# Two of five unit results taken a few slots later, and the first image loaded through another queue

**Profile.** How to read it: one execution, slowest core, us unless ns; L and a number is a source line. 1 busy time by engine, 2 the same in 40 slices (tenths; PEclk the granted TensorE clock), 3 DMA queues, 4 the chain that set the end, 5 groups by cost and what they waited for, 6 DMA issues and landing times.

```text
span 2712.5 us, 41333 instructions
## 1 busy us (share of the span) xinstructions
PE 2672.7 (99%) x15476; PEld 2248.5 (83%) x15476; DVE 1972.4 (73%) x2842; ACT 1782.2 (66%) x3147; POOL 1072.0 (40%) x840
## 2 busy tenths in 40 slices
PE   7999999999999999999999999999999999999999
PEld 5888888888888888888888888888888888888887
DVE  4986877858778686776867768677686776867854
ACT  5875766757667576675756657576675766757843
POOL 3343343434434434344433444343443333433342
PEclk9999999999999999999999999999999999999999
DMA  2210202102021120211212111021210102001000
GB/s 57 36 17 20 33 16 43 19 18 34 15 45 18 28 25 15 45 18 27 24 23 38 18 28 24 21 40 16 30 31 21 32 16 43 17 20 32 11 28 24
DMA packets 102647, 72.15 MB, mean 27 GB/s; under 512 B 75824, under 2 KB 77872, under 8 KB 102448
## 3 DMA queue, kind: packets, MB, share of 16 engines
q1 hardware_dynamic: 102448, 69.51, 14.5%
HBM read 52.44 MB, written 17.04 MB: 26 GB/s over the span
## 4 chain that ended last, share of the span: by engine, by line
PE 86%; DVE 9%; ACT 3%; issue 1%; POOL 0%; DMA 0%; SPq 0%; another core or an unknown queue 0%; DVEq 0%; ACTq 0%; POOLq 0%
PE ring L519 45%; PE acc L519 13%; PE tbank L709 13%; PE acc L742 7%; PE acc L740 7%; DVE pt_lo L933 4%; DVE negmax L1068 2%; ACT pt_hi L775 1%; DVE o_f L1055 1%; DVE x_stage L936 1%; ACT probs L784 1%; ACT o_f L881 1%; ACT q_st L775 0%; DMA o_f<-in_x_dram 0%; DVE spread L1028 0%
## 5 line engine op out<-in xcount | busy, mean ns | idle before, releaser
L775 ACT ACTIVATE pt_hi<-tbank 128x512 fp32r<-128x512 f32 x1280 | 701.2, 596 | 669.3 <-PE tbank L709 660.8
L933 DVE TENSOR_TENSOR pt_lo<-tbank,pt_hi 128x512 fp32r<-128x512 f32 x1280 | 822.2, 684 | 280.5 <-ACT pt_hi L775 270.9
L1068 DVE TENSOR_REDUCE negmax<-ring 128x1 f32<-128x1024 f32 x640 | 776.1, 1213 | 138.2 <-PE ring L519 137.7
L784 ACT ACTIVATE probs<-ring,negmax 128x1024 f32<-128x1024 f32 x640 | 717.0, 1120 | 56.8 <-DVE negmax L1068 51.9
L709 PEld LDWEIGHTS tbank<-ident_word,probs_word 128*128 128x128 f32 x5120 | 502.0, 139 | 111.4 <-DVE pt_lo L933 30.6
L709 PE MATMUL tbank<-ident_word,probs_word 128*128 128x128 f32 x5120 | 520.6, 243 | 8.9 <-DVE pt_lo L933 5.4
L519 PE MATMUL ring<-k_hh,q_st 128*128 128x512 f32 x1024 | 428.3, 418 | 4.4 <-POOL q_st L1194 2.2
L1156 POOL TENSOR_TENSOR probs<-probs,rden 128x1024 f32<-128x1024 f32 x128 | 242.5, 1896 | 439.3 <-DVE rden L1082 439.3
L742 PE MATMUL acc<-pt_lo,v_st 128*128 128x512 f32 x1024 | 402.0, 393 | 0.0
L519 PE MATMUL ring<-k_ll,q_st 128*128 128x512 f32 x1024 | 402.0, 393 | 0.0
L740 PE MATMUL acc<-pt_hi,v_st 128*128 128x512 f32 x1024 | 401.1, 392 | 0.0
(11 more groups left out here) (177 smaller groups left out, 4126.2 us busy)
## 6 DMA issues: line engine op xcount, KB each, us to landing
x_stage<-in_x_dram SPq DMA_DIRECT2D x31, 512.0 KB, 3.9
resid<-in_x_dram SPq DMA_DIRECT2D x30, 512.0 KB
out_dram<-resid SPq DMA_DIRECT2D x60, 256.0 KB, 2.3
rden_row<-rden_rows SPq DMA_DIRECT2D x64, 128.0 KB, 3.9
rden_rows<-rden SPq DMA_DIRECT2D x256, 1.0 KB
v_lo<-rden_rows SPq DMA_DIRECT2D x32, 128.0 KB, 4.9
q_st<-rden_rows SPq DMA_DIRECT2D x32, 128.0 KB, 4.3
resid_last<-in_x_dram SPq DMA_DIRECT2D x2, 512.0 KB
```

Source lines behind the costliest of these rows:

```text
L775: return nc.scalar.activation(dst, src, ACT.Identity, **kw)
L784: nc.scalar.activation(probs[:, b, :], ring[ring_buffer(tile)][:, :], ACT.Exp, bias=negmax[:, b:b + 1], accum_out=den[:, b:b + 1]).then_in ...
L933: return nc.vector.tensor_tensor(dst, src, hi.bitcast(F32), ALU.subtract)
L1068: nc.vector.tensor_reduce(negmax[:, b:b + 1], ring[ring_buffer(tile)][:, :], axis=AX.X, op=ALU.max, negate=True).then_inc(max_done, 1)
```

**Timings so far.**

| | before |
|---|---|
| time, median of 3 runs | 2714.05 us (2713.9 to 2715.03) |
| the profiled execution's own time | 2714.18 us |
| its span | 2712.5 us |
| TensorE busy | 2672.7 us (99%) |
| VectorE busy | 1972.4 us (73%) |
| ScalarE busy | 1782.2 us (66%) |
| GpSimd busy | 1072.0 us (40%) |
| share of the chain that ended last | PE 86%, DVE 9%, ACT 3%, issue 1% |
| TensorE's granted clock | 1.0 of full speed |

**Reference program.**

```python
# layer 0
xt = x.reshape(B, C, H * W).transpose(0, 2, 1)
qkv = (xt @ Wp.T + bp).reshape(B, -1, 4, 3 * 64)
q, k, v = jnp.split(qkv, 3, axis=-1)
attn = softmax(jnp.einsum('bihd,bjhd->bijh', q, k) * 64 ** -0.5, axis=2)
res = jnp.einsum('bijh,bjhd->bihd', attn, v).reshape(B, -1, 256)
x = (res @ Wo.T + bo + xt).transpose(0, 2, 1).reshape(B, C, H, W)
# layer 1
h = group_norm(x, norm_w, norm_b)            # 8 groups
q, k, v = jnp.split(jnp.einsum('oc,bchw->bohw', qkv_w, h), 3, axis=1)
attn = softmax(jnp.einsum('bnc,bcm->bnm', q, k) * 256 ** -0.5, axis=-1)
out = jnp.einsum('bnm,bmc->bnc', attn, v)    # tokens x channels
return x + jnp.einsum('oc,bc..->bo..', proj_w, out) + proj_b
```

**Modification.** Units that end in slot 5 of an image are taken by ScalarE, VectorE and GpSimd in slot 7, those that end in slot 21 in slot 24; this holds for the 15 images that have a start in the list. TensorE's own order is unchanged. The two loads of the first image, which stood in SyncE's queue behind six loads of the first layer's weights, are issued by ScalarE before its first instruction.

```diff
+LATER = {5: 7, 21: 24}
...
-    return slots
-SLOTS = make_slots()
+    late = {start + a: start + b for start in starts for a, b in LATER.items()}
+    return slots, late, {b: a for a, b in late.items()}
+SLOTS, LATE, TAKEN = make_slots()
...
+def taken(s):
+
+    assert s not in TAKEN or not finished(s)
+    return finished(TAKEN[s]) if s in TAKEN else None if s in LATE else finished(s)
...
-            for cc in range(CC):
-                sp.dma_start((x_stage[:, :], o_f[:, 1, :])[cc], x_t[0, cc]).then_inc(x_loaded, 16)
             sp.dma_start(raw_wo, Wo.rearrange("(a p) c -> p a c", p=P)).then_inc(w_loaded, 16)
...
+            for cc in range(CC):
+                act.dma_start((x_stage[:, :], o_f[:, 1, :])[cc], x_t[0, cc]).then_inc(x_loaded, 16)
             act.wait_ge(const_made, 3)
...
-                if finished(s):
-                    take_lower(finished(s))
+                if taken(s):
+                    take_lower(taken(s))
...
-                u, then = finished(s), value_tile(s + 1) if s + 1 < len(SLOTS) else None
+                u, then = taken(s), value_tile(s + 1) if s + 1 < len(SLOTS) else None
...
-                u = finished(s)
+                u = taken(s)
                 if u and u[0] == "H":
```

More of the change, by code:

```diff
@@ L191, in some @@
     return [x] if x else []
-H_DONE = [u for u in over_slots(lambda s: some(finished(s))) if u[0] == "H"]
+H_DONE = [u for u in over_slots(lambda s: some(taken(s))) if u[0] == "H"]
 SOFTMAX = over_slots(lambda s: some(softmax_tile(s)))
@@ L212 @@
     "acc_lower": H_DONE,
-    "acc_done": over_slots(lambda s: some(finished(s))),
+    "acc_done": over_slots(lambda s: some(taken(s))),
     "half_full": [f for f in fills_in_order() if f[0] in HALVED],
```

**Forecast.** TensorE was taken to bind where the change acts, with VectorE almost as full. From 2714.0 us, 9.6 us for the moved takes and 1.0 us for the earlier image load were subtracted, giving 2703.4 us, range 2700.0 to 2708.0 us.

**Effect.** About level: a run takes 0.25% less time than it did.

| | before | after |
|---|---|---|
| time, median of 15 runs each | 2714.72 us (2713.48 to 2717.70) | 2708.44 us (2705.53 to 2710.33) |
| ratio to before, 95% interval | | 0.9975 (0.9967 to 0.9983) |
| span of the profiled execution | 2712.5 us | 2706.7 us |

What follows compares the result with a forecast made beforehand.

Steps and rivals of the forecast that it cites:

- its first half: Slots 5 and 21: moving both takes into slots 7 and 24 gains 0.32 us for each of thirty, 9.6 us.
- its second: Start of the kernel: the first image, issued at once on ScalarE's own queue, lands earlier and gains 1.0 us.
- what limits the kernel: First layer's slots: TensorE binds, a plain slot lasting 2.56 us nearly all matmuls and transposes; VectorE is almost as full.
- one term: Start of the kernel: loading the first image on ScalarE's queue was counted as 1.0 us gained.
- thirty takes at 0.32 us: Slots 5 and 21 of 15 images: each take moved out saves 0.32 us, together 9.6 us.
- the add on the chain of waits: Slot 21, likewise slot 5: the take stands on the chain with 0.59 us; 0.32 us is lost over two slots.
- The takes cost nothing beside a filler: Slots 7 and 24: moved takes cost nothing, as slot 9 with both is one TensorE piece of 3.87 us.
- The strongest way to the other side: Slots 7 and 24: ScalarE's part delays the filler's split, 0.6 us thirty times, 2721 us; chance of slower by over 0.2%: 0.04.
- The step that failed: Start: ScalarE idled 1.54 us and VectorE 1.42 us for the first image; issuing it earlier gains 1.0 us.
- that sharing: Start: the image shares the DMA engines with the first weights, which the weight transposes wait for; of 1.4 us, 1.0 counted.

**Why the prediction was right in its first half and wrong in its second.**

The forecast was 2703.4 us. Measured was 2708.44 us, 0.4 us above the range of 2700.0 to 2708.0 us, and a gain of 6.3 us where 10.6 us were forecast. Of the 5.0 us between the two, 0.7 us is the kernel before, which took 2714.72 us beside the changed one and 2714.05 us when the forecast was made. The direction was right, and what limits the kernel was read rightly; one term had the wrong sign. In what follows a take is the fetching of a unit's result by ScalarE's copy and VectorE's add, a filler is an extra product that TensorE makes in some slots, and a plain slot is one without a filler.

- **The main cause: two takes of each image left plain slots in which VectorE had no room for them.** Forecast: thirty takes at 0.32 us, 9.6 us. Measured: with the takes moved and the load left as it was the kernel took 2705.69 us, 9.7 us under the 2715.39 us of the kernel before in the same series. Between the first and the last take its own trace shows 7.4 us gained, that of the changed kernel, which has the load too, 8.8 us. The size was read from one pair of slots in one image and held: at 27 of the 30 moved takes 0.30 to 0.40 us were gained. That the total of 9.7 us comes so near to 9.6 us is partly luck: its interval reaches from 6.8 to 14.1 us, and that trace also started 0.7 us earlier and lost 1.7 us at a pause.
- **Which engine had no room.** The forecast named the add on the chain of waits and VectorE's full slot. With ScalarE's copy left in its old slot and only VectorE's add (and GpSimd's scaling) moved, the kernel took 2705.15 us, so ScalarE's part alone cost nothing there, though the copy delays the splits in its slot.
- **The takes cost nothing beside a filler.** Forecast from slot 9, which already had both. In the changed kernel slot 7, with a filler and now a take, shows one unbroken piece of TensorE work of 3.88 us on the chain, as slot 9 did with 3.87 us, and from slot 24 to slot 25, the other new place, it took 5.28 us after and 5.30 us before. The strongest way to the other side, the copy delaying the filler's split by 0.6 us at each moved take and 2721 us in all, did not happen.
- **The step that failed: the image on ScalarE's queue, counted as a gain of 1.0 us.** The loads of the first image were moved out of SyncE's queue, where they stood behind the weights, to ScalarE's. The prediction said that the image would then share the DMA engines with the first weights, and priced that sharing at 0.4 us out of 1.4. The load moved alone made the kernel 2.2 us slower (2717.58 against 2715.39 us; the interval of the ratio reaches from 1.0000 to 1.0017). In the kernel before the start waited for the image, and the weights, from which a chain of transposes and splits leads to the same first product, had 1.5 us of slack behind it. The image's megabyte beside their 768 KB pushed their landing from 7.57 to 10.74 us, twice as far as that slack. Of the 3.17 us the slack took up 1.5, and 1.66 us were left at the first product. With half of the image on that queue the weights came at 9.37 us. The pause that was to be removed was smaller than it looked, too: the 1.54 us of ScalarE's waiting stand in the one trace of before, while in two traces of other kernels with the loads in SyncE's queue it waited 0.33 us and not at all. Against those the first product is 2.4 to 2.6 us later with the image on ScalarE's queue, which fits the 2.2 us in the times.
- **What that leaves open.** The two halves timed alone sum to 7.5 us of gain (9.7 less 2.2), the whole change gave 6.3 us; the intervals, each about 2 to 4 us wide either way, allow this. Part of the spread is TensorE's clock: over the fifteen runs of the changed kernel the eight with a mean granted clock of 1.000 took 2706.8 us on average, and the seven with 0.998 or 0.999 took 2709.3 us. That the load's move makes such drops more frequent is not seen: over all runs whose clock is on record, the mean was under 1.000 in 11 of 26 with the whole image on ScalarE's queue and in 11 of 25 with the loads as before. The start also varies by itself: in two kernels with the loads as before the first product came at 13.31 and 13.49 us, against 14.25 us in the trace of before.

**What to carry to other kernels.**

In a pipeline of slots look for the slots in which the second-busiest engine has no pause, and put optional work of that engine into the slots that TensorE itself makes long; a slot that already holds both kinds of work shows beforehand what it will cost. Before a transfer is issued earlier on another queue, look at what is in flight beside it and how much slack that has: here it had 1.5 us and lost 3.2. A pause seen in one execution at the start may be that execution's own; here it was 1.5, 0.3 and 0 us in three traces with the same loads. Price the move from the landing times of the transfers that are in flight together, not from the pause that is to be removed.

**What the runs showed of the hardware.**

One pause stands in every trace a little past the middle, at 1461 to 1470 us: ScalarE stopped between two instructions whose inputs were there, for 1.5 to 3.2 us in the six profiles (1.70 us before, 2.42 us after), and the profile gives only "remote" as what ended it. What it is isn't shown. TensorE then runs dry, for 1.1 to 2.0 us. In the kernel with only the takes moved it fell idle for 1.85 us and its clock dropped behind it; timeline, then windows:

```profile
1461.81 0.60 ACT L782 ACTIVATE pt_hi<-tbank 128x512 fp32r<-128x512 f32 x1 [1.72 <-remote]
...
1463.55 0.50 PE L526 MATMUL ring<-k_hh,q_st 128*128 128x512 f32 x1 [1.85 <-ACT probs L791]
```

```profile
1461.00:1464.00 3.00, 1.15 (x8) 0.90 (x8) 1.28 (x2) 2.19 (x4) 0.11 (x1) 1.00 0.71 254
1464.00:1467.00 3.00, 3.00 (x14) 2.32 (x12) 2.09 (x2) 0.48 (x2) 1.18 (x1) 0.58 0.13 14
1467.00:1470.00 3.00, 3.00 (x20) 2.56 (x18) 2.29 (x3) 2.48 (x5) 0.00 (x0) 0.85 0.00 0
```

The granted clock was 0.58 and 0.85 in the two windows behind the pause. The kernel before stood idle for 1.25 us at the same spot and kept 1.00, but so did the changed kernel after 1.79 us and the one with only the load moved after 1.98 us, so the length of this idle time alone doesn't say whether the clock falls. The two levels agree with the Trainium skill, TensorE: Matmul & The Clock Gate, section "What's actually happening", by which the clock gate passes half of the pulses of 2.4 GHz after idleness and all of them when TensorE is busy. This pause is in one of the three images in which a moved take seemed to gain nothing: the changed kernel's was 0.7 us longer than that of before. With only the takes moved, where ScalarE's pause was as long as that of before (1.72 against 1.70 us), that image still lost 1.7 us, and there the clock had fallen.
